# A graph layer with layer norm in one launch: how its three blocks end, and where the unused path sets itself up

## What was changed

The three blocks are opened with `no_gpsimd_drain=True`. In `general`, the counters are zeroed inside the branch, and so are the three memsets and the waits for them made.

```diff
-        with nc.Block(name="one_pass") as block:
+        with nc.Block(name="one_pass", no_gpsimd_drain=True) as block:
...
-        with nc.Block(name="ranges") as block:
+        with nc.Block(name="ranges", no_gpsimd_drain=True) as block:
...
                 self.engine, self.reg = engine, engine.alloc_register(name)
-                engine.reg_mov(self.reg, 0)
+
+            def clear(self):
+                self.engine.reg_mov(self.reg, 0)
...
-        def tile_by_tile(engine, own_part, chunk_part, tile_part):
+        def tile_by_tile(engine, counts, set_up_part, own_part, chunk_part, tile_part):
 
             with engine.If(engine.value_load(s.n_bad[0:1, 0:1], min_val=0, max_val=4 * s.E) > 0):
+                for count in counts:
+                    count.clear()
+                set_up_part()
                 with engine.Fori(0, TILES) as t:
...
-        with nc.Block(name="general") as block:
+        with nc.Block(name="general", no_gpsimd_drain=True) as block:
...
-                pool.memset(power[:, :], -0.5).then_inc(set_up, 1)
-                pool.memset(eps[:, :], EPS).then_inc(set_up, 1)
-                pool.memset(zeros[:, :], 0.0).then_inc(set_up, 1)
-                pool.wait_ge(set_up, 3)
-
                 last_row = pool.alloc_register("g_last_row")
-                pool.reg_mov(last_row, s.N - 1)
+
+                def set_up_part():
+                    pool.memset(power[:, :], -0.5).then_inc(set_up, 1)
+                    pool.memset(eps[:, :], EPS).then_inc(set_up, 1)
+                    pool.memset(zeros[:, :], 0.0).then_inc(set_up, 1)
+                    pool.wait_ge(set_up, 3)
+                    pool.reg_mov(last_row, s.N - 1)
...
-                dve.wait_ge(set_up, 3)
-                tile_by_tile(dve, own_part, chunk_part, tile_part)
+                tile_by_tile(dve, (items, tiles, chunks, own_steps), lambda: dve.wait_ge(set_up, 3), own_part, chunk_part, tile_part)
...
-                pe.wait_ge(set_up, 3)
...
-                tile_by_tile(pe, own_part, chunk_part, tile_part)
+                tile_by_tile(pe, (items, tiles), lambda: pe.wait_ge(set_up, 3), own_part, chunk_part, tile_part)
```

More of the change, by code:

```diff
@@ L1254, in tile_part @@
                     pool.wait_ge(stored, tiles.value() * 16)
-                tile_by_tile(pool, own_part, chunk_part, tile_part)
+                tile_by_tile(pool, (items, tiles, chunks, own_steps), set_up_part, own_part, chunk_part, tile_part)
             @block.vector
```

## The program it belongs to

```python
h = jnp.maximum(_layernorm(x, axis=-1), 0.0)            # x: 50000 x 512, fp32
x_l = h @ W_l.T + b_l                                   # W_l, W_r: 512 x 512
agg = jax.ops.segment_sum(x_l[src], dst, num_segments=N_NODES)
deg = jax.ops.segment_sum(jnp.ones_like(src), dst, num_segments=N_NODES)
out = x + agg / jnp.maximum(deg, 1.0)[:, None] + h @ W_r.T
```

## Baseline

| what | value |
| --- | --- |
| median of 3 executions | 1760.3 us (1760.07 to 1760.87) |
| the profiled execution, own time | 1759.8 us |
| its span | 1758.3 us |
| granted TensorE clock, mean | 0.991 |
| busy PE / DVE / ACT / POOL | 97% / 81% / 59% / 76% of the span |
| last instruction of VectorE's work in `one_pass` starts | 1745.17 us |

### Profiler output for the unedited kernel

How to read it: one execution, slowest core, us unless ns; L and a number is a source line. 1 busy time by engine, 2 the same in 40 slices (tenths; PEclk the granted TensorE clock), 3 DMA queues, 4 the chain that set the end, 5 groups by cost and what they waited for, 6 DMA issues and landing times. The chain is left out here.

```text
span 1758.3 us, 27231 instructions
## 1 busy us (share of the span) xinstructions
PE 1697.5 (97%) x8922; PEld 899.1 (51%) x8923; DVE 1431.5 (81%) x3288; ACT 1035.3 (59%) x1605; POOL 1344.6 (76%) x1511
## 2 busy tenths in 40 slices
PE   4999999999999999899999999999998999999996
PEld 2555555555555555455555554555554455555553
DVE  8999999878996666688888878887887888888873
ACT  3666666666666666555655656665565565656562
POOL 5777788778777776888878778877878778878861
PEclk8999999999999999999999999999999999999998
DMA  5455555555555554334444444444444444444440
GB/s 165 162 172 173 168 177 176 181 176 169 178 170 179 175 173 150 123 113 133 139 140 129 140 132 134 145 133 130 144 138 131 134 152 146 154 145 143 157 131 36
DMA packets 85396, 261.36 MB, mean 149 GB/s; under 512 B 20962, under 2 KB 20962, under 8 KB 85256
## 3 DMA queue, kind: packets, MB, share of 16 engines
q0 software_dynamic: 83440, 256.77, 45.4%
q1 hardware_dynamic: 1817, 2.86, 0.5%
HBM read 173.82 MB, written 102.60 MB: 157 GB/s over the span
## 5 line engine op out<-in xcount | busy, mean ns | idle before, releaser
L904 PE MATMUL bank<-weights,turned 128*128 128x512 f16 x3128 | 741.9, 380 | 2.7 <-ACT turned L396 2.7
L341 POOL DMA_INDIRECT out_dram<-result,ids x391 | 402.5, 1029 | 144.2 <-issue 96.0
L319 POOL DMA_INDIRECT rows<-in_x_dram,ids x391 | 419.3, 1072 | 100.2 <-issue 83.3
L904 PEld LDWEIGHTS bank<-weights,turned 128*128 128x128 f16 x3128 | 288.9, 98 | 391.7 <-ACT turned L396 73.2
L396 ACT ACTIVATE turned<-bank 128x512 f16<-128x512 f32 x391 | 233.3, 597 | 322.9 <-PE bank L928 321.4
L779 DVE TENSOR_TENSOR turned<-bank,turned 128x512 f16<-128x512 f32 x391 | 268.6, 687 | 142.4 <-ACT turned L396 141.7
L795 DVE SCALAR_TENSOR_TENSOR result<-bank,fold,bias 128x512 f32<-128x512 f32 x391 | 289.2, 740 | 96.9 <-PE bank L942 96.8
L410 ACT ACTIVATE h<-rows,norm 128x512 f32<-128x512 f32 x391 | 315.0, 806 | 65.1 <-DVE norm L844 56.0
L319 POOL DMA_INDIRECT rows<-in_x_dram,src_ids x259 | 268.8, 1038 | 79.2 <-issue 70.0
L938 PE MATMUL bank<-weights,mix_turned 128*128 128x512 f16 x1312 | 310.0, 379 | 1.2 <-ACT mix_turned L430 1.2
L430 ACT ACTIVATE mix_turned<-bank 128x512 f16<-128x512 f32 x164 | 97.8, 597 | 295.8 <-PE bank L914 295.8
(11 more groups left out here) (183 smaller groups left out, 1090.4 us busy)
## 6 DMA issues: line engine op xcount, KB each, us to landing
rows<-in_x_dram,ids POOLq DMA_INDIRECT x391, 3.5
out_dram<-result,ids POOLq DMA_INDIRECT x391
rows<-in_x_dram,src_ids POOLq DMA_INDIRECT x259, 3.5
raw_w<-in_L_gnn_W_r_dram SPq DMA_DIRECT2D x1, 1024.0 KB, 5.5
raw_w<-in_L_gnn_W_l_dram SPq DMA_DIRECT2D x1, 1024.0 KB, 7.7
dst_parts<-in_dst_dram SPq DMA_DIRECT2D x1, 293.0 KB, 3.3
bias<-in_L_gnn_b_l_dram SPq DMA_DIRECT2D x1, 256.0 KB, 7.9
zone_buffer<-zone_keys SPq DMA_DIRECT2D x2, 48.0 KB, 1.8
```

Of the source, the lines that this page charges most:

```text
L319: pool.indirect_dma_start(out=rows[:, row % RING, :], out_offset=None, in_=x[:, :], in_offset=bass.IndirectOffsetOnAxis(ap=index, axis=0), ...
L341: pool.indirect_dma_start(out=out[:, :], out_offset=bass.IndirectOffsetOnAxis(ap=ids[:, c:c + 1], axis=0), in_=result[:, (k - 2) % RESULTS ...
L904: pe.matmul(out_banks[k % 4][:, :], turned[:, k % 2, 0, f, :], weights[:, 0, part, f, :], start=False, stop=False, skip_group_check=True)
```

## On the chip

The kernel needs nearly the same time, 0.31% less.

| what | before | after |
| --- | --- | --- |
| median, executions timed side by side | 1760.3 us (1760.07 to 1762.34, 7) | 1755.35 us (1753.66 to 1756.64, 7) |
| the profiled execution, own time | 1759.8 us | 1753.66 us |
| its span | 1758.3 us | 1752.1 us |

The ratio is 0.9969, with an interval from 0.9958 to 0.9981: 3.3 to 7.4 us less. The two spans are 6.2 us apart, the two medians 5.0 us, and the executions of the changed kernel lie 3 us apart. Both want an explanation.

What follows compares the result with a forecast made beforehand. The prediction took the end behind the last tile, where nothing overlaps, as what the change shortens: 6.3 us of drain plus 0.6 us in the third block, 6.9 us, takes 1760.3 to 1753.4 us, range 1752.3 to 1756.0 us.

Steps and rivals of the forecast that it cites:

- The drain lies bare on the path and goes: Behind the last tile, GpSimd's drain from 1747.5 us lies wholly on the path setting the end; removing it saves 6.28 us.
- It does not come back inside the time: The removed 6.28 us drain was expected not to return within the measured time; being put off to program's end was the counter-case.
- the two later drains: GpSimd's drains in the second and third blocks: claimed short, their removal freeing nothing worth counting.
- It is bookkeeping for a thousand DMAs: First block's end: data already landed, so the 6.28 us drain is GpSimd's bookkeeping after its thousand indirect DMAs.
- The third block shrinks by 0.6 us: Third block: register moves and the wait for memsets leave the path, so it shrinks to the second's length, 0.6 us less.

## Review

### Why the prediction was right, and which term was not

**The drain lies bare on the path and goes: right.** The forecast took 6.28 us for it. With the change VectorE is released from the first barrier at 1747.8 instead of 1754.1 us, and the span falls from 1758.3 to 1752.1 us. The main cause of the measured gain is this: GpSimd's sequencer spent 6.28 us in a drain behind the last store's landing at 1747.5 us, with every other engine at the barrier and nothing moving, and no drain of GpSimd is left to pay it.

**It does not come back inside the time: right, on a condition the forecast did not see, and so in part by luck.** It called the two later drains too short to count. With the drain left out of the first block alone, the second block's drain, 34 ns long before, took 6,280 ns, and the kernel 1759.71 us against 1760.37. The flag on the second block looked worthless in the trace of before and is what holds the gain; that the third's does the same is argued, not run. With all three, nothing is paid before the measured end: time less span stays at 1.5 to 1.7 us. Whether something pays it after that can't be seen here.

**It is bookkeeping for a thousand DMAs: not shown.** One more drain at step 300 left 312 DMAs for the last one, which still took 5.61 us. The cost hardly follows the count.

**The third block shrinks by 0.6 us: wrong, it measured 0.** This is the term that was mis-sized. With the set-up move alone the kernel took 1760.46 us against 1760.37, no gain. VectorE's branch does come 0.8 us sooner, but from the branch to VectorE's drain 1.3 us pass instead of 0.7, and the block takes 2.4 us as before. The forecast held that only the set-up makes the third block longer than the second, and that what stands behind the branch would move up with it. It does not. In six traces, with the set-up ahead of the branch or behind it, the drain starts 1.77 to 1.83 us after an 8 KB piece of program begins to load, 1.2 to 1.5 us behind VectorE's jump in the second block; where that piece came 0.28 us later, the gap behind the branch was some 0.3 us longer. The set-up ran beside this and cost next to nothing. Only where GpSimd's long drain lay in between, and the piece was 7.3 us old, did VectorE get from branch to drain in 0.55 us. That the load is the cause is argued from these distances; no run takes it away.

The Trainium skill's page "Runtime: NRT & Kernel Launch", section "Instruction fetch mechanics", says that a taken branch whose target lies outside the two pages at hand has to wait for a DMA of the target page. The traces agree in part: pieces of program begin to load 1.1 to 1.5 us behind branches, and VectorE's drain keeps its distance from one of them, but TensorE reaches its own drain 0.42 us after its branch in the third block and 0.7 us ahead of the 16 KB piece that starts 1.13 us after that branch.

**The predicted 1753.4 us against the median of 1755.35 us.** 0.6 us of the 1.95 us is the term above. The rest is the start, which the forecast took to be the same in every execution. Most traces run alike from the third tile on, but the first tiles come up to 2.3 us late: in one traced execution of the changed kernel the last eviction starts at 1745.78 us, 2.24 us later than before, in another at 1743.57 us, 0.03 us later, and in the third at 1745.34 us, 1.80 us later. Of the 2.24 us, 1.4 us are a stretch at granted clock 0.50 that fell on TensorE's first dense work, and 0.84 us are loads that landed late. Taken over 18 executions of the changed kernel and 44 of the one before, the means are 1755.2 and 1760.8 us, 5.6 us apart; fastest against fastest it is 6.1 us (1753.66 and 1759.75 us), close to the drain. Late starts made up 12 of those 18 executions and 14 of those 44; whether the change has a part in that is open. The range of 1752.3 to 1756.0 us held the median.

### What to carry to other kernels

Look at what stands behind the last store: drains and barriers are not counted as busy, and only the rows of the block's closing line showed the 6.28 us. A drain that takes 34 ns may be short only because an earlier one has paid, so take such costs away all together or not at all, and ask of each removal what will pay next. Taking work from in front of a branch gained nothing here, as something that did not count from the branch ended last. Before such a removal is priced, ask what else the end of the block keeps its distance from. And a transfer that appears inside the span after a change is not always new: here two pieces of program had been loading just behind the end of the span all along.

A gain of 0.3% has to be read beside the spread of the start: here the medians of seven showed 5.0 us, the two spans 6.2 us and the means over all 62 executions 5.6 us.

### What the runs showed of the hardware that was not expected

- GpSimd's drain behind indirect DMAs that have landed takes 5.6 to 6.3 us: 6,280 ns in three traces (the kernel before, the set-up moved alone, the drain moved to the second block), and 5,607 ns for the last 312 of the DMAs. The next drain, with no indirect DMA between, takes 34 to 46 ns in the second block. The 6,280 ns did not depend on how long ago the DMAs had landed: it was the same with the drain 0.1 us and 1.3 us behind GpSimd's last wait.
- The same program's 391 tiles keep their distances to within about 0.1 us over 1,700 us in six of the eight traces; a delay of 2.24 us at the start was still 2.24 us at the end.
- Half clock (1.2 GHz) for 13.4 us cost nothing where TensorE was waiting for others (the last evictions with and without it start 0.03 us apart), and for 3.4 us it cost 1.4 us where TensorE was not waiting.
- A 16 KB piece of program starts to load 1.12 to 1.14 us after TensorE's branch in the third block in all seven traces that have one, and TensorE's drain comes 0.42 us after the branch, before that load starts.
